# GNN kernel: node MLP on the normed input rows beside layer zero's scatter, and GpSimd's edge transfers spread over TensorE's units

### What is the reference?

```python
def _L0_gnn_ref(x, edge_index, edge_attr, weight):
    row, col = (edge_index[0], edge_index[1])
    x_j = x[col]
    ...
    out = jax.ops.segment_sum(msg, row, num_segments=N_NODES)
    return out

def _L1_gnn_ref(x, edge_index, pre_w1, pre_b1, pre_w2, pre_b2, conv_w, conv_b, post_w1, post_b1, post_w2, post_b2):
    h = jax.nn.relu(x @ pre_w1 + pre_b1) @ pre_w2 + pre_b2
    src, dst = (edge_index[0], edge_index[1])
    msg = jax.nn.relu(h[src] @ conv_w + conv_b)
    agg = jax.ops.segment_sum(msg, dst, num_segments=h.shape[0])
    h = jnp.concatenate([h, agg], axis=-1)
    out = jax.nn.relu(h @ post_w1 + post_b1) @ post_w2 + post_b2
    return jnp.tanh(out)
...
    edge_index = jnp.stack([src, dst])
    h = jnp.maximum(_layernorm(x, axis=-1), 0.0)
    x = x + _L0_gnn_ref(h, edge_index, edge_attr_2, L0_gnn_weight)
    h = jnp.maximum(_layernorm(x, axis=-1), 0.0)
    x = x + _L1_gnn_ref(h, edge_index, ...)
```

### What does the change do?

The node MLP reads the normed rows of the input (`h0`) and no longer those of layer zero's output (`h1`). Nodes that are the destination of an edge get their rows from the edge MLP, which reads `h1` as before; for a node that is the source of an edge and the destination of none, the MLP's row is now computed from `h0`.

So only the first of seven turns of layer zero's scatter (56 of 392 transfers) and the counts stay in layer zero's stage; the other six and the mending of the last row run on GpSimd in the node MLP stage. There the add and norm are done in 16 pieces of half the size, from unit 92 on, one in three units. The results of the node MLP are stored by the queue of SyncE and not by GpSimd. GpSimd gathers ahead for 3 edge chunks (168 transfers) and no longer for 6 (336), behind the last stored piece of `h1`; in the edge MLP it issues 84 transfers per chunk, and before each six of them it waits for one more of TensorE's 14 units. The ordering by destination, the weight folding and the tile order's stores move ahead of layer zero's messages, and the counts no longer wait for the scatter's groups. The rows fetched ahead lie in the buffer of layer zero's messages.

```diff
@@ -35,7 +35,7 @@
 NCHUNK = 32
 NG, NS = 4, 8
 QUAD, MIDS = 4, 5
-AHEAD = 6
+AHEAD, LEAD, HELD = 6, 3, 1
 KINDS = {"m": 0, "z": 1}
 EPS = 1e-5
...
-def scatter_part(st, block, nc, s, name, o, scans, msgs, table, paced=None):
+def scatter_part(st, block, nc, s, name, o, scans, msgs, table, first=0, last=TURNS):
...
-        for t in range(TURNS):
+        for t in range(first, last):
...
-                if paced is not None:
-                    pool.sem_inc(paced, 1)
-        for g in range(RING):
-            ring.done(pool, OUT + g, 16 * GROUP * TURNS)
-        pool.sem_inc(tick, 1)
-
-    ring.end_phase(range(OUT, OUT + RING), 16 * GROUP * TURNS)
+        if last == TURNS:
+            for g in range(RING):
...
     @block.tensor
     def _(pe):
         pe.wait_ge(loaded, 16 * (4 + 4 * H2))
-        scans.done(pe, TURNS)
         for k in range(H2):
...
-def fetch_rows(pool, ring, table, rows, numbers, kind, c):
+def fetch_rows(pool, ring, table, rows, numbers, kind, c, pace=None):
 
     b, e = c % AHEAD, KINDS[kind]
     for k in range(CHUNK):
+        if pace is not None:
+            pace(k)
...
-    PIECE, PACE = 100, 10
+    PIECE, PACE, WHEN = 50, 3, 92
     PIECES = NODE_COLS // PIECE
...
-        src, dst = node_rows(table), node_rows(out)
+        src, dst = node_rows(first_table), node_rows(out)
+        beside(ph, block)
 
         @block.sync
         def _(sp):
-            norm.load(sp, 0)
-            norm.load(sp, 1)
-            norm.store(sp, 0)
-            stored = 1
-            for c in range(CHUNKS):
-                needed = (NCHUNK * (c + 1) - 1) // PIECE
-                while stored < PIECES and (stored <= needed or PACE * stored <= NS * (c - 2)):
-                    if stored + 1 < PIECES:
-                        norm.load(sp, stored + 1)
-                    norm.store(sp, stored)
-                    stored += 1
-                sp.wait_ge(norm.stored, 32 * (needed + 1))
+            def load(c):
                 wait(sp, split, c - 1)
                 node_dma(sp, rows[:, c % 2, :], src[:, c * W:(c + 1) * W], landed[c % 2])
+
+            def store(c):
+                sp.wait_ge(back_ok, c + 1)
+                node_dma(sp, dst[:, c * WO:(c + 1) * WO], res_rows[:, c % 2, :], put[c % 2])
+
+            load(0)
+            load(1)
+            for u in range(UNITS):
+                c, q = u // NS, u % NS
+                if q == 0 and c + 2 < CHUNKS:
+                    load(c + 2)
+                if q == 3 and c > 0:
+                    store(c - 1)
+                if u == WHEN - 2:
+                    sp.wait_ge(mended, 1)
+                    norm.load(sp, 0)
+                piece, step = (u - WHEN) // PACE, (u - WHEN) % PACE
+                if 0 <= piece < PIECES - 1 and step == 0:
+                    norm.load(sp, piece + 1)
+                if 1 <= piece < PIECES + 1 and step == 0:
+                    norm.store(sp, piece - 1)
+            store(CHUNKS - 1)
+            for b in range(2):
+                sp.wait_ge(put[b], 32 * ((CHUNKS + 1 - b) // 2))
             sp.wait_ge(norm.stored, 32 * PIECES)
...
-                    ring.done(dve, PUT + c % 2, 16 * (c // 2))
+                wait(dve, put[c % 2], 32 * (c // 2))
...
-            at = (0, 1, 1, 2, 5, 5, 7, 7, 8, 8, 9)
+            at = (0, 0, 0, 0, 1, 1, 2, 2, 2, 2, 2)
...
-            ahead = [(kind, c) for c in range(AHEAD) for kind in "mz"]
-            first = PACE * PIECES // NS - 1
-            for c in range(CHUNKS):
-                pool.wait_ge(back_ok, c + 1)
-                pool.sem_inc(tick, 1)
-                pool.dma_start(dst[:, c * WO:(c + 1) * WO], res_rows[:, c % 2, :]).then_inc(ring.sems[PUT + c % 2], 16)
-                if c == first:
-                    pool.wait_ge(norm.stored, 32 * PIECES)
-                    pool.sem_inc(tick, 1)
-                if first <= c < first + len(ahead):
-                    fetch_rows(pool, ring, table, edge_rows, tiles[KINDS[ahead[c - first][0]]], *ahead[c - first])
-            for b in range(2):
-                ring.done(pool, PUT + b, 16 * ((CHUNKS + 1 - b) // 2))
-    for b in range(2):
-        s["ring"].end_phase((PUT + b,), 16 * ((CHUNKS + 1 - b) // 2))
-
-
-def tile_order_part(st, block, nc, name, o, flats, same_flat, tiles, first_numbers, ident, banks, taken):
+            pool.sem_inc(mended, 1)
+            pool.wait_ge(norm.stored, 32 * PIECES)
+            pool.sem_inc(tick, 1)
+            for c in range(LEAD):
+                for kind in KINDS:
+                    fetch_rows(pool, ring, table, edge_rows, tiles[KINDS[kind]], kind, c)
...
         pe.wait_ge(landed, 48)
-        pe.wait_ge(*taken)
+        scans.done(pe, TURNS)
         for a in range(3):
...
+    EACH = 3 * CHUNK // (2 * Q)
...
+            def follow(c, first):
+
+                def pace(k):
+                    if (first + k) % EACH == 0:
+                        pool.wait_ge(turned, 2 * Q * c + (first + k) // EACH + 1)
+                        pool.sem_inc(tick, 1)
+
+                return pace
+
+            def put(n, pieces, pace=None):
 
                 b, c = n % 2, min(n, NC - 1)
                 pool.wait_ge(back_ok, n + 1)
                 pool.sem_inc(tick, 1)
-                for k in [G * p + g for p in pieces for g in range(G)]:
+                for m, k in enumerate([G * p + g for p in pieces for g in range(G)]):
+                    if pace is not None:
+                        pace(m)
                     pool.indirect_dma_start(
                         out=out, out_offset=bass.IndirectOffsetOnAxis(ap=tiles[2][:, c * CHUNK + k:c * CHUNK + k + 1], axis=0),
                         in_=res_rows[:, b, k * (F + 1):(k + 1) * (F + 1)], in_offset=None).then_inc(ring.sems[PUT + b], 16)
 
-            def fetch(kind, c):
-
-                pool.wait_ge(split[kind], c - AHEAD + 1)
-                pool.sem_inc(tick, 1)
-                fetch_rows(pool, ring, table, rows, tiles[KINDS[kind]], kind, c)
-
-            fetch("m", AHEAD)
+            def fetch(kind, c, pace=None):
+
+                if c >= AHEAD:
+                    pool.wait_ge(split[kind], c - AHEAD + 1)
+                    pool.sem_inc(tick, 1)
+                fetch_rows(pool, ring, table, rows, tiles[KINDS[kind]], kind, c, pace)
+
             for c in range(NC):
-                if c + AHEAD < NC:
-                    fetch("z", c + AHEAD)
+                if c + LEAD < NC:
+                    for kind in KINDS:
+                        fetch(kind, c + LEAD, follow(c, CHUNK * KINDS[kind]))
                 if c >= 1:
-                    put(c - 1, ALL)
-                if c + 1 + AHEAD < NC:
-                    fetch("m", c + 1 + AHEAD)
+                    put(c - 1, ALL, follow(c, 2 * CHUNK))
...
-            pace(dve, r)
             c.do(nc.vector.tensor_tensor_scan(seen[:, :, r], o["same"][:], hot[:, :, r], 0.0, ALU.mult, ALU.add))
...
+            edge_rows = msgs[:].rearrange("p j f -> p (j f)")[:, 0:AHEAD * 2 * CHUNK * F].rearrange("p (a e f) -> p a e f", a=AHEAD, e=2)
...
-                basis_part(st, block, nc, s, attr, basis, msgs[:, :, F], split_in(0), split_in(2 * BASIS))
-
-                @block.tensor
-                def _(pe):
-                    pe.wait_ge(*loaded)
-
-                scans, _ = message_part(st, block, nc, s, "msg0", tables["h0"], F, by_src, wpad, basis, BASIS * BASIS, F, msgs, banks, ready=gathered)
-
-                @block.vector
-                def _(dve):
-                    nc.vector.memset(carry[:, F:F + 1], 0.0).then_inc(carry_set, 1)
-
-                made = carry_part(st, block, nc, s, "carry0", by_src, scans, carry[:, 0:F], bank)
-                order_part(st, block, nc, s, "order_b", sorted_dst, by_dst, [(kind[:], 2)], room, lambda sp: scans.done(sp, TURNS))
-                taken = fold_part(st, block, nc, s, d, w, banks, scans)
+                laid = basis_start(st, block, nc, s, attr, split_in(0), split_in(2 * BASIS))
+                order_part(st, block, nc, s, "order_b", sorted_dst, by_dst, [(kind[:], 2)], room, 1)
+                basis_end(st, block, nc, basis, split_in(0), *laid, msgs[:, :, F])
                 places = []
                 for q in range(8):
                     rows = slice(F * q, F * (q + 1))
@@ -2719,21 +2739,32 @@
                     places.append((w["post_b2"][rows, :], d["L1_gnn_post_b2"].rearrange("(p a) -> p a", a=1)))
                 pad_part(st, block, nc, "pad1", [w["post_w2"][:]], places)
                 split_part(st, block, nc, "wsplit", F, HID, [(slice(0, HID), d["L1_gnn_pre_w1"])], w["stack"], 8)
-                tile_order_part(st, block, nc, "tiles", by_dst, flats, same_flat, tiles, w["number"], s["ident"], banks, taken)
-                paced = st.sem("paced")
-                count_beside(nc, s, by_dst, kind, inverse, basis[:, :, 0:RELS], basis[:, :, RELS:2 * RELS], scans, Part(st, "count"), block,
-                             lambda eng, n: eng.wait_ge(paced, n + 1))
```

(152 more changed lines are left out.)

9 lines of the change are left out of this document (1 added, 8 removed).

### What did one profiled run look like?

The page is one execution under the profiler, slowest core; times in us unless marked ns, Lnnn a source line. Parts: engine busy times, 40 slices in busy tenths (PEclk is TensorE's granted clock), DMA queues, the critical chain, the costliest instruction groups (busy, mean ns, idle before and its releaser), DMA issues. The chain is left out here.

```text
span 8861.2 us, 51971 instructions
## 1 busy us (share of the span) xinstructions
PE 3703.1 (42%) x13686; PEld 1923.0 (22%) x13749; DVE 3338.2 (38%) x7179; ACT 1611.7 (18%) x3020; POOL 5820.4 (66%) x5981
## 2 busy tenths in 40 slices
PE   4644436400899999989916655202300000000000
PEld 1101124300344444434404445201200000000000
DVE  8967647600654444544457743101301010000000
ACT  5856500000443332222200000001200000000000
POOL 3767777777017657775327767775577777777775
PEclk9755567655999999999957755556655555555555
DMA  6000000100111100000021122102311111111002
GB/s 192 4 11 19 15 17 7 26 7 6 56 35 21 19 21 15 19 15 13 12 65 16 20 20 14 17 20 83 82 13 15 13 15 11 13 10 7 7 7 63
DMA packets 288668, 229.96 MB, mean 26 GB/s; under 512 B 174761, under 2 KB 260173, under 8 KB 283983
## 3 DMA queue, kind: packets, MB, share of 16 engines
q0 software_dynamic: 191360, 62.66, 8.1%
q1 hardware_dynamic: 95462, 156.50, 6.1%
q10 hardware_dynamic: 1548, 7.40, 0.3%
HBM read 112.75 MB, written 113.33 MB: 26 GB/s over the span
## 5 line engine op out<-in xcount | busy, mean ns | idle before, releaser
L2552 POOL DMA_INDIRECT prop_rows<-step,places x1176 | 1115.5, 949 | 365.0 <-issue 357.5
L1218 PE MATMUL steps_bank<-ident,msgs 128*16 128x128 f32 x4 | 1.5, 382 | 2009.4 <-DVE msgs L929 2009.4
L1699 PE MATMUL nmlp_mid_ps<-nmlp_hid,w_self 128*128 128x500 f32 x1600 | 704.0, 583 | 0.7 <-DVE nmlp_mid L1810 0.6
L1956 POOL DMA_INDIRECT t_mlp<-emlp_res_rows,tile_write x392 | 400.3, 1021 | 297.6 <-DVE emlp_res_rows L2144 178.0
L2573 DVE TENSOR_TENSOR msgs<-prop_rows,weight 128x128 f32<-128x128 f32 x196 | 57.9, 295 | 1376.8 <-DMA prop_rows<-step,places 1376.8
L1006 POOL DMA_INDIRECT layer_rows<-t_h,b_gather x392 | 376.3, 960 | 256.5 <-POOLq L86 135.7
L758 POOL DMA_INDIRECT sorted_once<-low_a_data,low_a_place x392 | 392.7, 1002 | 228.1 <-issue 118.9
L758 POOL DMA_INDIRECT sorted_src<-high_a_data,high_a_place x392 | 394.8, 1007 | 141.1 <-issue 118.6
L1613 POOL DMA_INDIRECT edge_rows<-t_h,tile_src x392 | 395.5, 1009 | 132.3 <-issue 118.9
L1282 POOL DMA_INDIRECT t_agg<-msgs,a_write_i x392 | 401.1, 1023 | 119.4 <-issue 119.4
L1613 POOL DMA_INDIRECT edge_rows<-t_h,tile_dst x392 | 391.9, 1000 | 119.5 <-issue 119.5
(11 more groups left out here) (409 smaller groups left out, 9253.4 us busy)
## 6 DMA issues: line engine op xcount, KB each, us to landing
prop_rows<-step,places POOLq DMA_INDIRECT x1176, 2.7
t_agg<-zero SPq DMA_DIRECT2D x12, 1400.0 KB
nrel_sums<-t_agg SPq DMA_DIRECT2D x25, 672.0 KB
emlp_same<-same_flat SPq DMA_DIRECT2D x14, 896.0 KB
step<-msgs SPq DMA_DIRECT2D x18, 448.0 KB, 2.7
t_mlp<-nmlp_res_rows POOLq DMA_DIRECT2D x25, 265.6 KB, 2.8
sorted_once<-low_a_data,low_a_place POOLq DMA_INDIRECT x392, 2.1
sorted_src<-high_a_data,high_a_place POOLq DMA_INDIRECT x392, 2.1
```

The lines of the kernel that those rows point to most:

```text
L1699: last = nc.tensor.matmul(mid_ps[:, h, 0:M], w["self"][:, j, h * P:(h + 1) * P], hid[:, u % 2, j, :], start=(j == 0), stop=(j == 1))
L1956: pool.indirect_dma_start(out=out, out_offset=bass.IndirectOffsetOnAxis(ap=tiles[2][:, c * CHUNK + k:c * CHUNK + k + 1], axis=0), in_=res_ ...
L2552: pool.indirect_dma_start(out=rows[:, g, k * width:(k + 1) * width], out_offset=None, in_=table, in_offset=bass.IndirectOffsetOnAxis(ap=ga ...
```

### How long did it take before?

| | before |
|---|---|
| median of 3 runs | 8878.32 us (8873.54 to 8879.27) |
| the profiled execution | 8862.92 us |
| span of the profile | 8861.2 us |
| TensorE busy (matmul) | 3703.1 us, 42% |
| VectorE busy | 3338.2 us, 38% |
| ScalarE busy | 1611.7 us, 18% |
| GpSimd busy | 5820.4 us, 66% |
| mean DMA rate | 26 GB/s |

### What did the forecast say?

Layer zero's scatter was taken as bound by GpSimd alone, the node MLP and most of the edge MLP by TensorE. 446 + 24 - 22 - 35 - 16 = 397, so 8878 - 397 = 8481 us; expected 8480, between 8430 and 8570.

### Did it help?

The edit saved 3.8% of the run time.

The changed kernel takes 8540.17 us (median of 8 runs, 8534.29 to 8543.45) against 8878.49 us before (median of 8, 8873.39 to 8882.1): 338 us less, a ratio of 0.9619 with a 95% interval of 0.9608 to 0.9629.

A forecast was written before the change was run, and what follows sets the result against it.

The forecast's parts named there:

- the edge MLP's term: Edge MLP: GpSimd, with 168 transfers more, falls behind; VectorE's stall for a result buffer grows, stage 15 to 20 us longer.
- The overlap, with the front's losses: Before the node MLP: 336 transfers moved gain 446 us, no wait for normed rows 24, work ahead of messages loses 22.
- The crowded norm and the wait for the table: Node MLP: norm squeezed into 48 units, and a first add that may wait for the mended table, cost about 35 us.
- Pacing changes little: Edge MLP: pacing itself changes little, since GpSimd lags anyway; no size given.
- The strongest way to end slower: Every edge chunk takes GpSimd's 109 us plus waits, 280 us; norm stalls TensorE 150 more: about 8900 us; slower 0.03.

### Why was the prediction right, and where its terms were wrong?

The main cause of the measured 338 us is that 336 of layer zero's 392 scatter transfers now run while TensorE computes the node MLP, which needs neither GpSimd nor the scattered table for its first 92 units. It does not need the table because it now reads the normed input; for a node that is the source of an edge and the destination of none this is another value than the reference's, so the gain is not one of order alone. With those transfers alone put back in front of the node MLP, that stage began 424 us later and the kernel took 8938.69 us where the kernel before took 8861.20. The prediction of 8480 us (8430 to 8570) held the measured 8540 us, but its sum was 397 us of gain, 59 us too much, and nearly all of that is the edge MLP's term.

- *The overlap, with the front's losses, brings 446 + 24 - 22 = 448 us.* The total was right: the node MLP's first rows are loaded 446.2 us earlier. Its parts were each off, and it is luck that they cancel. The scatter left ahead of the stage is 432 us shorter and not 446 (520 us from the first transfer's start to the last one's end before, 88.8 us for 56 transfers after, where the predicted 1.33 us each would be 74, since the counts now press on them; last section). From there to the first rows 29 us are saved and not 24. The messages end about 15 us later and not 22 (the scatter's first transfer starts at 1694.59 us, before at 1679.95).
- *The crowded norm and the wait for the table cost about 35 us.* The wait for the table came as told; the size was low, 47.9 us (the stage that it took as 922 us is 925.7 in its own rows). Against 36.3 us for eight units where nothing else runs, the eight around the first add take 17 us longer, with 13.8 us of waiting for the table, and the 48 with the norm take 32 us longer together. The prediction put the norm's price on VectorE; the runs put most of it on ScalarE, which waits 106 us in order for VectorE's centred rows and so lets TensorE wait 28 us for the hidden layer. With ScalarE's two steps one unit later the stage was 21.5 us shorter.
- *In the edge MLP GpSimd falls behind, and VectorE's wait for a result buffer grows from some 58 to 76 us, so the stage is 15 to 20 us longer.* The mechanism was right, and this is the term that was mis-sized: the stage is 70.7 us longer, and the wait grows from 47.2 to 110.9 us. Counted as all time over 85.7 us per chunk, the stall before was near the 58, some 54 us (four chunks from 3714.88 to 4112.04 us), and the stall after was the miss, 125 us (seven chunks from 3314.36 to 4039.44 us). GpSimd's 109 us per round was right (109.6 measured over five rounds). TensorE's chunk was not: it was worked out as (1300 - 58)/14 = 89 us, which spreads the stage's start and end over the chunks, and the chunk is 85.7 us, in the kernel before as well. So the point at which the buffer is wanted came out too late, 1092 us into the stage, where six more chunks of 85.7 us from 3314.36 us would reach it at 1063; and GpSimd's 11 rounds end at 3951.50 - 2765.78 = 1186 us and not 1168. A chunk held up by GpSimd costs 109.6 - 85.7 = 23.9 us, and three further chunks fetched inside the stage cost three of these, 72 us. With the lead of six chunks three waits were seen, with the lead of three six; the lead was not changed by itself. When a third of a round's transfers was left out, no wait was left and the stage fell by 125 us.
- *Pacing changes little, since GpSimd lags anyway.* Right: without the waits for units the ratio was 0.9611 against 0.9619, and the stage 3.9 us shorter.
- *The sum has no term for what lies behind the edge MLP.* 8.7 us are gained there. From the start of the last indirect transfer to the first load of the final stage it is 3.4 us instead of 12.2; the change uses another number of semaphores, and the clearing of spent ones falls elsewhere, but that was read from the program and not tried alone, so the cause stays open.
- *The strongest way to end slower: GpSimd's 109 us in every chunk.* It came in part: five of the 14 chunks took it in full. By the prediction's own prices this way leaves 448 - 280 - 150 = 18 us of gain, 8860 us; its "about 8900" rests on waits that it does not price.

The Trainium skill, "Perfetto Trace Analysis", section "What 'DMA-bound' means", names an issuing engine whose track is full of DMA slices as a limit of its own beside the DMA engines, since that time is the making of descriptors. The trace agrees that the issuing engine is the limit: late in the edge MLP GpSimd is 76.6 us busy of 100 with 0.3 us of issue between transfers, while the DMA engines' share is 0.06.

### What carries over to other kernels?

A stage that only one engine works in is worth moving whole beside a stage that needs neither that engine nor its result, and the price is paid where that engine had been used to run ahead: count its work per round against the other engine's round, and read the round from two marks inside the stage, not as the stage divided by its rounds. Where one engine is the slower of the two, every round that moves into its reach costs the full difference of the rounds, here 23.9 us. An in-order engine that serves two pipelines should reach the step that waits on the slower pipeline only when its input is about to be ready.

### What did the runs show of the hardware that was not expected?

GpSimd's transfers are held up by VectorE's work with two inputs in SBUF. In the timeline of layer zero's stage after the change (start us, duration us):

```profile
1725.89 0.97 POOL L1280 DMA_INDIRECT t_agg<-msgs,a_write_i  x1 [0.30 <-issue]
...
1726.45 6.54 DVE L2258 SCALAR_TENSOR_TENSOR basis<-b_first,count_carry,basis 128x392 f32<-128x392 f32 x8
1727.16 1.02 POOL L1280 DMA_INDIRECT t_agg<-msgs,a_write_i  x1 [0.30 <-issue]
1728.49 5.35 POOL L1280 DMA_INDIRECT t_agg<-msgs,a_write_i  x1 [0.31 <-issue]
...
1748.64 3.42 DVE L2282 TENSOR_TENSOR basis<-basis 128x3136 f32<-128x3136 f32 x1
1749.76 3.14 POOL L1280 DMA_INDIRECT t_agg<-msgs,a_write_i  x1 [0.30 <-issue]
1752.10 3.42 DVE L2284 TENSOR_REDUCE count_own_count<-basis 128x392 f32<-128x3136 f32 x1
1753.21 0.97 POOL L1280 DMA_INDIRECT t_agg<-msgs,a_write_i  x1 [0.30 <-issue]
```

One transfer takes 5.35 us instead of 0.97 and ends 0.85 us after the eight VectorE instructions; another takes 3.14 us and ends 0.84 us after a product of two tiles, and beside the reduction that follows, with one input, it is 0.97 us again. The 56 transfers beside the counts take 88.8 us (1694.59 to 1783.4), where 56 at the usual distance of 1.27 us would take 71. Beside the node MLP, where VectorE is 44 us busy of 100, the transfers keep 76.5 us and 78 in 100 us. The Trainium skill, "SBUF — State Buffer", section "Who interferes with whom", says that a VectorE instruction with two SBUF inputs contends with a GpSimd instruction that reads SBUF, and calls the contention an exclusive lock; the 5.35 us agree with that. It also reports a probe in which `tensor_tensor` did not stall DMA; here the 3.14 us beside one differ, and the measurement decides. That the second input is what holds the transfers up was read from the timeline and not tried by itself.
